# Seven products instead of eight for the second layer of three batches, in a phase of its own

## The diff under test

For batches 1 to 3 fc2 too is done as seven products of 2 by 2 blocks (two token halves by two halves of the hidden layer's alternate chunks by two pairs of output tiles). Each product has 8 steps along the hidden dimension and 2 output tiles, 3 matmuls each: 7 x 8 x 2 x 3 = 336 for a batch. fc1 of a batch and fc2 of a batch become two phases, one after the other. In the second, a pair of steps is done first for one output tile, then for the other. Batch 0 keeps eight products in fc2, with its fc1 in a phase of its own too. GpSimd forms the sums of hidden tiles (`t3`, `second_of`) and, in `sum_round`, the sums of weight blocks, which are split and sent to DRAM in eight rounds during the fc1 phase of batch 1 and in four during those of batches 2 and 3. The results of the seven products reach the output tiles by `evict`. The small jobs of the pooling all lie in the fc1 phase now. After the last product of the last batch the transposes of both halves' rows are left to do. The jobs use four PSUM banks during the first phase where they had two.

```diff
+ORDER1 = [(P1, 0), (P5, 0), (P4, -1), (P6, 0), (P3, 0), (P2, 0), (P7, 0)]
+Q11, Q12, Q21, Q22 = range(4)
+ORDER2 = [P1, P2, P6, P5, P7, P3, P4]
+Q_OF = {P1: Q11, P2: Q21, P6: Q11, P5: Q11, P7: Q12, P3: Q22, P4: Q21}
+STEPS = len(ORDER2) * PAIRS
+KEPT = {P7: 0, P4: 1, P5: 2, P6: 3, P3: 4}
+EVICTS = [(c, o) for c in ("C11a", "C11b", "C12a", "C22a", "C22b", "C12b", "C21") for o in range(2)]
+EVICT_OF = {P1: ["C11a"], P2: ["C11b"], P6: ["C12a"], P5: ["C22a"], P7: ["C22b"], P3: ["C12b"], P4: ["C21"]}
...
-HSR = 3
+HSR = 4
...
-        w2s = nc.dram_tensor("w2s", (HC, P, 2, SHARED), f32, kind="Internal").ap()
-        exs = nc.dram_tensor("exs", (NB + 1, HC, P, 2, PART), f32, kind="Internal").ap()
+        w2a = nc.dram_tensor("w2a", (2, PAIRS // 2, P, 2, 2, 2 * P), f32, kind="Internal").ap()
+        exs = nc.dram_tensor("exs", (NB, PAIRS // 2, P, 5 * 4 * P), f32, kind="Internal").ap()
...
+        fA, fF, fG = [hA, yb[0]], hF, yb[1]
+        sb_banks, sc_banks = [hF, yb[1]], [yb[2], yb[3]]
+        plain_y = {1: [hA, hF, j0, j1], 0: yb}
...
+            def load_w2(b, u):
+                i, q, slot = ORDER2[u // 4], u % 4, u % W2R
+                if i in (P1, P2):
+                    sp.dma_start(w2c[:, slot, :].bitcast(f32), w2a[0 if i == P1 else 1, q].rearrange("p o a n -> p (o a n)")
+                                 ).then_inc(w2_in[slot], 16)
+                    return
+                kept = slice(KEPT[i] * D, (KEPT[i] + 1) * D)
+                sp.dma_start(w2c[:, slot, 0:D].bitcast(f32), exs[0, q][:, kept]).then_inc(w2_in[slot], 16)
+                sp.dma_start(w2c[:, slot, D:2 * D].bitcast(f32), exs[b, q][:, kept]).then_inc(w2_in[slot], 16)
...
+            def t3(b, p):
+                pool.wait_ge(gelu_done, GELU[b, p, Q22])
+                nc.gpsimd.tensor_tensor(h(p, Q12), h(p, Q22), h(p, Q12), ALU.subtract).then_inc(t3_done, 1)
...
+            def second_of(b):
+                done = 3 * PAIRS * (b - 1)
                 for p in range(PAIRS):
+                    pool.wait_ge(hslo, hs_count(b, p))
+                    pool.wait_ge(t3_done, (b - 1) * PAIRS + p + 1)
+                    nc.gpsimd.tensor_tensor(h(p, Q11), h(p, Q12), h(p, Q11), ALU.add).then_inc(tsum, 1)
+                for p in range(PAIRS):
+                    pool.wait_ge(hslo, hs_count(b, PAIRS + p))
+                    pool.wait_ge(tsum, done + p + 1)
+                    nc.gpsimd.tensor_tensor(h(p, Q21), h(p, Q21), h(p, Q11), ALU.subtract).then_inc(tsum, 1)
+                for p in range(PAIRS):
+                    pool.wait_ge(hslo, hs_count(b, 2 * PAIRS + p))
+                    pool.wait_ge(tsum, done + PAIRS + p + 1)
+                    nc.gpsimd.tensor_tensor(h(p, Q11), h(p, Q22), h(p, Q11), ALU.subtract).then_inc(tsum, 1)
...
+            def product(b, p, i):
+                bank = fF if i in (P5, P3) else fG if i == P2 else fA[p % 2]
+                w, x_, first = W_OF[i], X_OF[i], i in (P1, P5, P2)
...
+            def fc2(b, n, o):
+                i, p, u = ORDER2[n // PAIRS], n % PAIRS, n // 2
+                slot, hslot, own = u % W2R, n % HSR, u * 2 == n
+                bank = (sc_banks if i in (P2, P5, P3) else sb_banks)[o]
+                pe.wait_ge(hslo, hs_count(b, n))
+                pe.wait_ge(w2_in[slot], W2_IN[b, u])
+                if p == 0:
+                    if i == P1:
+                        pe.wait_ge(add_done, ADD[b, PAIRS - 1, P2 if o else P3])
+                    elif i == P2:
+                        pe.wait_ge(bank_read[6 + o], jobs_on(6 + o, b - 1))
                     else:
+                        pe.wait_ge(evicted, EV[b, {P6: "C11a", P5: "C11b", P7: "C12a", P3: "C22a", P4: "C22b"}[i], o])
+                first = i in (P1, P2, P5)
+                w = o * D + (p % 2) * 2 * P
+                three(bank[:, :], w2c[:, slot, w:w + P], w2c[:, slot, w + P:w + 2 * P], hs[:, hslot, 0, :], hs[:, hslot, 1, :],
+                      first and p == 0, p == PAIRS - 1, not first).then_inc(fc2_done, 1)
...
-            def step(kind, b, p):
-                product(kind, b, p, P1)
-                product(kind, b, p, P5)
-                group(0)
-                product(kind, b, p, P6)
-                group(1)
-                jobs(0)
-                product(kind, b, p, P3)
-                group(2)
-                product(kind, b, p, P7)
-                group(3)
-                jobs(1)
-                product(kind, b, p, P2)
-                group(4)
-                product(kind, b, p, P4)
-                for i in (5, 6, 7):
-                    group(i)
...
+            def phase_one(b):
                 for p in range(PAIRS):
+                    for k, (i, back) in enumerate(ORDER1):
+                        if p + back >= (b == 0):
+                            product(b, p + back, i)
+                        if b > 0:
+                            for task in POST.get((p, k), []):
+                                job(b, task)
+                product(b, PAIRS - 1, P4)
+            def phase_two(b):
+                for n in range(0, STEPS, 2):
+                    for o in range(2):
+                        fc2(b, n, o)
+                        fc2(b, n + 1, o)
+                    if b == NB - 1 and n == STEPS - 4:
+                        job(NB, ("attn", 1))
...
+            plain_pair()
+            phase_one(0)
+            plain_fc2()
+            for b in range(1, NB):
+                phase_one(b)
+                phase_two(b)
...
+            def evict(b, c, o):
+                product_, (t, oc) = {"C11a": (P1, (0, o)), "C11b": (P2, (0, o)), "C12a": (P6, (1, o)), "C22a": (P5, (1, 2 + o)),
+                                     "C22b": (P7, (1, 2 + o)), "C12b": (P3, (1, o)), "C21": (P4, (0, 2 + o))}[c]
+                bank = (sc_banks if product_ in (P2, P5, P3) else sb_banks)[o]
+                dve.wait_ge(fc2_done, fc2_count(b, ORDER2.index(product_) * PAIRS + PAIRS - 1, o))
+                y = y_tiles[t, oc]
+                if c in ("C11b", "C22b", "C12b"):
+                    dve.wait_ge(evicted, EV[b, {"C11b": "C11a", "C22b": "C22a", "C12b": "C12a"}[c], o])
+                    ins = nc.vector.tensor_tensor(y, bank[:, :], y, ALU.add)
+                else:
+                    dve.wait_ge(xres_in[t, oc], 16 * (b + 1))
+                    ins = nc.vector.scalar_tensor_tensor(y, bank[:, :], bias_of(b, oc), y, ALU.add, ALU.add)
+                ins.then_inc(evicted, 1)
```

More of the change, by code:

```diff
@@ L66 @@
 PLAIN_W = [A11, A21, A12, A22]
-UNITS = 2 * HC
+PLAIN_Q = [Q11, Q21, Q12, Q22]
 WARM = 8
-FILLS_BEFORE = {("stats",): 2, ("bc", 0): 4}
-W2R = 4
-HSR = 3
[L77 to L104, removed]
@@ L151 @@
[L151 to L173, removed]
@@ L176, in at, with numbered, fc1_order @@
[L176 to L189, removed]
+def numbered(keys):
+    return {key: n + 1 for n, key in enumerate(keys)}
+def fc1_order(b):
+    out = []
+    for p in range(PAIRS):
+        for k, (i, back) in enumerate(ORDER1):
+            if p + back >= (1 if b == 0 else 0):
+                out.append(((p, k), p + back, i))
+    return out + [((PAIRS, 0), PAIRS - 1, P4)]
@@ new lines @@
+ROUND_BY = {n: key for key, n in ROUNDS.items()}
+JOB = {}
+BANK_TURNS = {}
+for b_ in range(NB):
+    if b_ < NB - 1:
+        tasks_ = [task for place in sorted(POST) for task in POST[place] if task[0] in BANK]
+        banked_ = [(task, JOB_BANKS[i % len(JOB_BANKS)]) for i, task in enumerate(tasks_)]
+    else:
+        banked_ = EARLY + LATE
+    for task_, bank_ in banked_:
+        JOB[b_, task_] = (len(JOB) + 1, bank_, BANK_TURNS.get(bank_, 0))
+        BANK_TURNS[bank_] = BANK_TURNS.get(bank_, 0) + 1
@@ L192, in build, with jobs_on @@
+def jobs_on(bank, b):
+    return max(turn + 1 for (b_, _), (_, bank_, turn) in JOB.items() if bank_ == bank and b_ <= b)
 def build(nc, x, tok_e, tok_t, fc1_w, fc2_w, exp_w, exp_b, W1, biases, out):
@@ new lines, in x1_tiles @@
+        def x1_tiles(b, t):
+            if b == NB:
+                return [[s[:, (4 * t + oc) // 2, (4 * t + oc) % 2, :] for oc in range(OC)] for s in (xch, xcl)]
+            return [[s[:, 4 * t + oc, :] for oc in range(OC)] for s in (xnh, xnl)]
+        xfull = {c: hst[:, i, :] for c, i in zip(range(CH), (9, 3, 7, 11, 0, 4, 1, 5))}
+        rows_a, rows_b = over("xch", "rows_a", 6, skip=8), over("xcl", "rows_b", 2, skip=8)
+        last_rows = [rows_a[:, c, :] for c in range(6)] + [rows_b[:, c, :] for c in range(2)]
@@ L353, in wait @@
         def wait(eng, s, value):
-            if not (isinstance(value, int) and value <= 0):
+            if value > 0:
                 eng.wait_ge(s, value)
-        def wait_used(eng, kind, b, pos):
-            eng.wait_ge(bank_read[bank_of(kind, pos)], bank_turn(kind, b, pos) + 1)
-        def gate(eng, s, value):
-            wait(eng, s, value)
-            eng.sem_inc(passed, 1)
-        def run(eng, part):
-            part("first", 0)
-            with eng.Fori(1, NB) as b:
-                part("loop", b)
```

(221 more changed lines are left out.)

1385 lines of the change are left out of this document (665 added, 720 removed), and 3 rows, old and new, of the table POST.

## What the kernel has to compute

```python
h = gelu(einsum('bnd,hd->bnh', x, fc1_w) + fc1_b)            # 512 -> 2048, exact gelu
shared = einsum('bnh,sh->bns', h, fc2_w) + fc2_b             # 2048 -> 384
expert_x = einsum('bnh,bph->bnp', h, experts_w[indices]) + experts_b[indices][:, None, :]   # 2048 -> 128
x = x + concatenate([shared, expert_x], axis=-1)

attn_in = tanh(einsum('bsd,da->bsa', x, W1) + b1)            # 512 -> 128
scores = einsum('bsa,a->bs', attn_in, v)
p = softmax(where(mask, scores[:, None, :], -1e30), axis=-1) # mask: prefix, postfix or all but itself, by a token
x = x + einsum('bjl,bld->bjd', p, x) / mask.sum(-1)[..., None]
```

## Baseline

| | |
|---|---|
| time, median of 3 | 772.03 us (771.55 to 773.52) |
| span of the profiled execution | 769.8 us |
| TensorE matmul (PE) busy | 760.3 us, 99%, 3474 matmuls |
| VectorE (DVE) busy | 397.2 us, 52% |
| ScalarE (ACT) busy | 390.0 us, 51% |
| GpSimd (POOL) busy | 135.1 us, 18% |
| DMA | 176.94 MB, 230 GB/s mean |

### Its profile

How to read it: one execution, slowest core, us unless ns; L and a number is a source line. 1 busy time by engine, 2 the same in 40 slices (tenths; PEclk the granted TensorE clock), 3 DMA queues, 4 the chain that set the end, 5 groups by cost and what they waited for, 6 DMA issues and landing times.

```text
span 769.8 us, 11532 instructions
## 1 busy us (share of the span) xinstructions
PE 760.3 (99%) x3474; PEld 622.6 (81%) x3474; DVE 397.2 (52%) x691; ACT 390.0 (51%) x678; POOL 135.1 (18%) x200
## 2 busy tenths in 40 slices
PE   8999999999999999999999999999999999999996
PEld 6788888888888888888888888888888888888875
DVE  6955667572445332755445433285355533336766
ACT  6856665553546523554446632445354663244645
POOL 3273230400011121320001022050000202205002
PEclk9999999999999999999999999999999999999999
DMA  6899898877874558868786466886787556688642
GB/s 219 288 345 328 306 343 270 280 231 223 247 215 151 178 191 273 272 196 253 216 231 208 148 193 216 275 265 185 234 263 215 177 166 223 208 286 239 192 136 110
DMA packets 130716, 176.94 MB, mean 230 GB/s; under 512 B 10064, under 2 KB 97632, under 8 KB 130656
## 3 DMA queue, kind: packets, MB, share of 16 engines
q1 hardware_dynamic: 130496, 176.20, 72.7%
q0 software_dynamic: 160, 0.01, 0.0%
HBM read 136.33 MB, written 39.85 MB: 229 GB/s over the span
## 4 chain that ended last, share of the span: by engine, by line
PE 93%; issue 2%; ACT 1%; DVE 1%; DMA 1%; SPq 1%; POOL 0%; POOLq 0%; ACTq 0%
PE y L803 15%; PE y L805 15%; PE y L804 15%; PE hA L803 7%; PE hA L805 7%; PE hA L804 7%; PE hF L803 6%; PE hF L805 5%; PE hF L804 5%; PE j L910 2%; DMA xrb<-in_x 1%; PE j L875 1%; PE j L872 1%; PE j L873 1%; PE j L966 1%
## 5 line engine op out<-in xcount | busy, mean ns | idle before, releaser
L803 PE MATMUL y<-hs,w2c 128*128 128x512 f32 x512 | 200.5, 392 | 0.0
L805 PE MATMUL y<-hs,w2c 128*128 128x512 f32 x512 | 199.4, 389 | 0.0
L804 PE MATMUL y<-hs,w2c 128*128 128x512 f32 x512 | 199.3, 389 | 0.0
L803 PEld LDWEIGHTS y<-hs,w2c 128*128 128x128 f32 x512 | 96.1, 188 | 20.6 <-issue 1.0
L805 PEld LDWEIGHTS y<-hs,w2c 128*128 128x128 f32 x512 | 96.1, 188 | 20.1
L804 PEld LDWEIGHTS y<-hs,w2c 128*128 128x128 f32 x512 | 96.2, 188 | 19.7
L803 PE MATMUL hA<-xch,w1c 128*128 128x512 f32 x252 | 99.7, 395 | 1.5 <-DVE xcl L1377 0.7
L805 PE MATMUL hA<-xch,w1c 128*128 128x512 f32 x252 | 98.5, 391 | 0.0
L804 PE MATMUL hA<-xcl,w1c 128*128 128x512 f32 x252 | 98.4, 391 | 0.0
L1094 ACT ACTIVATE hst<-hst,bcol 128x512 f32<-128x512 f32 x62 | 43.9, 721 | 85.2 <-DVE hst L1583 85.2
L1377 DVE TENSOR_TENSOR hs<-gb,hs 128x512 fp32r<-128x512 f32 x64 | 43.9, 717 | 62.4 <-ACT hs L1040 62.4
(11 more groups left out here) (298 smaller groups left out, 1110.0 us busy)
## 6 DMA issues: line engine op xcount, KB each, us to landing
w2c<-w2s SPq DMA_DIRECT2D x114, 384.0 KB, 3.6
w1c<-w1s SPq DMA_DIRECT2D x24, 768.0 KB, 4.4
w2c<-exs SPq DMA_DIRECT2D x114, 128.0 KB, 4.1
w1c<-w1s SPq DMA_DIRECT2D x48, 256.0 KB, 3.5
w1c<-w1s SPq DMA_DIRECT2D x24, 512.0 KB, 4.1
x1T<-in_x SPq DMA_DIRECT2D x32, 256.0 KB, 5.8
w1s<-w1c SPq DMA_DIRECT2D x8, 768.0 KB, 4.5
w2s<-w2c SPq DMA_DIRECT2D x16, 384.0 KB, 4.4
```

The source lines that it names most:

```text
L803: nc.tensor.matmul(ps, ah, bh, start=first, stop=False, skip_group_check=onto)
L804: nc.tensor.matmul(ps, ah, bl, start=False, stop=False, skip_group_check=onto)
L805: return nc.tensor.matmul(ps, al, bh, start=False, stop=last, skip_group_check=onto)
```

## Measured

Slower: a run takes 16.9% more time than it did.

The changed kernel takes 902.76 us (median of 4, 898.86 to 906.97) where the kernel before took 771.79 us beside it: 1.169 times as long, 95% interval 1.165 to 1.173. The prediction was 752 us.

What follows compares the result with a forecast made beforehand. The prediction took TensorE to bound the kernel, busy for 760.3 of 769.8 us. Its terms, -33 for matmuls, +6 for fc1 stalls, +4 for the first batch and +3 for the tail, gave -20 us: 752 us, range 743 to 766.

Steps and rivals of the forecast that it cites:

- 144 matmuls of 0.23 us off TensorE, 33 us: fc2, three batches: 384 matmuls drop to 336 each, taking 33 us off the path that sets the end.
- ScalarE at 0.64 us and VectorE at 0.72 us for every 1.4 us of matmuls leaves room in the fc2 phase.: fc2 phase: these ScalarE and VectorE times per 1.4 us of matmuls leave room for the evictions; no stall term.
- About 2 us of stalls for each fc1 phase.: Three fc1 phases: in-order ScalarE queue, whose exponentials wait for GpSimd, costs about 2 us each, 6 us in the sum.
- a share of busy time, about 80%: fc1 phase: copies, GELUs, pooling jobs and weight-split rounds estimated to keep ScalarE busy for about 80% of it.
- a deadline of 2.8 us: fc1 phase: a product needing a snapped bank comes two products, 2.8 us, after the one that filled it.
- 4 us in the first batch, 3 us in the tail.: First batch: 4 us of stalls, weights also split there; tail: 3 us for transposes of four more row blocks with splits.
- The slow side: ScalarE and VectorE queues miss the 2.8 us window in most pairs: 782 us; slower by over 0.3% given 0.06.

## Afterwards

### Why the prediction was wrong

**Main cause.** Seven products in place of eight took 144 matmuls of 0.23 us off TensorE, 33 us, and that part came true. The change also made new work for the other engines and put fc1 and fc2 apart, so that a late result had no other matmuls to hide behind, and TensorE waited: the kernel went from 772 to 903 us. Leaving the GpSimd sums of hidden tiles out of the fc2 phases gave back 36.4 us. Leaving the 16 rounds of splitting summed weights out of the fc1 phases gave back 47.0 us more, taken from the kernel that already had the other repairs. Changing only the order of SyncE's queue (the wait until the last round has reached DRAM stood before a load of fc1's weights, and the load of the mask's type behind the end of fc2) gave back 24.7 us with no work left out. These are 108 of the 131 us that the kernel is slower; 83 of the 108 came from leaving new work out. Putting the first exponentials earlier gave 7.7 us, though it added six table loads of ScalarE, and, with all else mended, narrowing the pooling's exponentials and adds 12.3 us. With all of this the kernel took 772.8 us, 130 us less. How the gain divides between the rounds and the pooling's work depends on the order in which they were taken away.

**"ScalarE at 0.64 us and VectorE at 0.72 us for every 1.4 us of matmuls leaves room in the fc2 phase."** This step failed. The two times are means of a kernel in which GpSimd was busy for 18% of the time and formed no sums of hidden tiles. A VectorE subtraction that began beside a GpSimd sum took 1.76 us, and 0.68 us where none was running when it began. The fc2 phases took 92.6, 93.0 and 86.6 us; without the sums 76.8, 77.5 and 80.6 us. The prediction gave the time of GpSimd's sums no term at all, though the change more than doubles its busy time, from 135 to 324 us. The Trainium skill, "SBUF — State Buffer", section "SBUF: two separate sides", says that VectorE and GpSimd share one pair of ports, held by one instruction at a time and not divided, and that a VectorE instruction with two SBUF inputs takes part in this against a GpSimd instruction that reads SBUF. The times here agree with that: a subtraction that began 0.44 us after a sum ended 0.54 us after the sum did.

**"About 2 us of stalls for each fc1 phase."** The mechanism was named rightly: copies and adds that a product needs two products later stand behind other work in queues that are in order. The size was wrong by more than ten times: the three phases lost 43, 25 and 22 us. The rounds and the pooling's work were turned into a share of busy time, about 80%, and a share says nothing of a deadline of 2.8 us. In fact ScalarE was busy for only 47 to 51% of these phases and VectorE for 43 to 44%. At one place VectorE had 5.0 us of splits and logits in one piece before an add; two GELUs, a table load of 1.28 us and the exponentials stood behind that add, and TensorE waited 6.2 us for them.

**Queues of loads.** The prediction counted no time for SyncE. Its queue is in order too, and in batch 2 it stood still from 534 to 541 us until 1280 KB had reached DRAM, while the load for the last fc1 product waited behind; TensorE then waited 9.1 us. With that wait and the loads right behind it put one product later, TensorE waited 2.4 us.

**"4 us in the first batch, 3 us in the tail."** The first batch took 12 us more than before and still 11 us more with everything else mended. In it TensorE had five waits of 1.1 to 4.6 us for splits of VectorE, 12 us together, the longest before the first fc2 matmul; in the kernel before such waits had come to 1.3 us. No run took them away, and their cause stays open. The tail took 14.3 us more, 42.9 in place of 28.6 us. Most of it was not the transposes: the mask's type was loaded only after the last fc2 matmul, GpSimd then built the mask in 5.5 us, and ScalarE's queue begins the tail with two copies that wait for it. TensorE waited 11.0 us. With the type loaded earlier it waited 3.4 us and the tail was 7 us longer than the one before; TensorE was busy for 3.8 us more of it, near the 3 us of the prediction.

**The clock.** It was not in the sum. The same 3324 matmuls kept TensorE busy for 773.9 us at a mean granted clock of 0.942, and for 736.4 us at 0.990 when most waits were gone. So the waits cost up to 37 us beyond their own length; these 37 us are inside the gains above. The Trainium skill, "TensorE: Matmul & The Clock Gate", section "What's actually happening", gives 1.2 and 2.4 GHz as the only levels. The two distances between matmuls here, 0.43 and 0.23 us, agree.

**What the fewer matmuls were worth.** With all waits but a few gone, the three batches took 180.6, 180.7 and 183.4 us where each had taken 187.2 us: 17 us less and not 33, since about 4 us a batch were still lost and one job of the tail now stands in the last. The first batch took 11 of these 17 us and the tail 6. So even that kernel, without the sums and rounds and with only 8 columns of the pooling's exponentials and adds, only drew level with the one before.

**The slow side.** The prediction's way to a slower kernel was 1.5 us lost in each of 24 pairs, 782 us in all, at 6 chances in 100. In the fc1 phases the losses were of that kind but fell on 11 of the 24 pairs, 2 to 14 us each, 90 us together; the rest, in fc2, in the first batch and in the tail, was not in it.

### What to carry to other kernels

When TensorE is busy for 99% of the time, fewer matmuls help only as far as the work that replaces them, and the work that used to hide between them, still meets every deadline: list the new instructions of every engine and queue, GpSimd's and SyncE's too, and compare the longest uninterrupted piece with the distance between a result and its use. A busy share says nothing of this. Before work is given to an idle GpSimd, look what VectorE does at that time: an idle engine is not free if its work doubles the time of the one that TensorE waits for.

### What was not expected of the hardware

- A 128 by 512 subtraction of VectorE from SBUF took 0.68 us alone and up to 1.78 us when it began beside a GpSimd addition of the same size. The addition rose from about 1.3 to 1.66 us when it began beside the subtraction.
- After 6.2 us of idle time TensorE's matmuls stood 0.43 us apart for some 3 us, then 0.23 us. Seven waits of 2.1 to 6.2 us brought the mean granted clock of an fc1 phase to 0.90.
- A store of 1280 KB took 6.2 us at the median and 9.3 us when four loads of the next batch's input and four of weights went beside it; a queue that waits for it holds all later loads.
- Putting some exponentials in front of GELUs and leaving the others behind them added six table loads of ScalarE, 1.28 us each, to a kernel with the same arithmetic.
